# A layer norm that only centres, a bf16 copy of x in DRAM, and transposes on TensorE, in an attention and expert kernel on eight cores

### What is the reference?

```python
# x: (2, 4096, 4096) f32
x = x + _layernorm(attn(_layernorm(x), Wq, Wk, Wv, Wo))      # sigmoid attention, window 512
x = x + _layernorm(ffn(_layernorm(x), base_W, router_W, lora_A, lora_B))

def _layernorm(x, eps=1e-5):
    return (x - mean(x)) / sqrt(var(x) + eps)

def ffn(x, ...):
    base = x @ base_W.T
    probs = softmax(x @ router_W.T)                # 8 experts, top 2 kept
    rw = top_vals / sum(top_vals)
    mid = (x @ lora_A) * w_dense                   # w_dense: rw at the two experts, 0 elsewhere
    return base + (mid @ lora_B) * 2
```

### Which lines change?

The second norm no longer divides by its standard deviation ahead of the matmuls. ScalarE's one pass over a tile applies the first norm's scale and a bias that also takes the mean of x away; VectorE adds x in bf16, and the sum, which then has mean zero, goes as it is to `z_scratch` and to the transposes. The variance of the sum enters in two places: as the scale of the softmax's exponent, and as an eps of its own for each row in the final norm (`eps8`). x comes from a bf16 copy in DRAM, which GpSimd's queue makes during attention. TensorE transposes 128x128 blocks between the matmuls of groups 60 to 67, and ScalarE evicts them, eight blocks at a time, into `ln2T`. Three piece loads wait for later groups, and the order of work on VectorE and ScalarE is new.

```diff
+    xb_dram = nc.dram_tensor("xb_scratch", [TOWN, D], BF16, kind="Internal").ap()
-    xc = [sb(f"xc_{i}", (128, 512), F32, M1 + 15072 + 2048 * i) for i in range(3)]
+    xb = [sb(f"xb_{i}", (128, 2048), BF16, M1 + 15072 + 4096 * i) for i in range(2)]
...
# SyncE
+                def load_xb(t, hf):
+                    if t >= 1:
+                        sync.wait_ge(s_z, 2 * (t - 1) + hf + 1)
+                    sync.dma_start(out=xb[hf][:, :], in_=xb_dram[t * 128:(t + 1) * 128, 2048 * hf:2048 * hf + 2048]).then_inc(s_xb[hf], 16)
...
# GpSimd
+                    if h >= 8 and h % 2 == 0 and h < 24:
+                        t = (h - 8) // 2
+                        gpsimd.dma_start(out=xb_dram[t * 128:(t + 1) * 128, :], in_=x_ext[(t + 2) * 128:(t + 3) * 128, :]).then_inc(s_xbd, 16)
...
+                    if 36 <= g < 39:
+                        gpsimd.wait_ge(s_g, 65 + 2 * (g - 36))
                     load_piece(g)
...
# TensorE
+                def ln2_transposes(t, g):
+                    G = 4 * t + g
+                    tensor.wait_ge(s_z, 2 * t + g // 2 + 1)
+                    if G >= 2:
+                        tensor.wait_ge(s_lpe, G - 1)
+                    for k in range(8):
+                        mm = tensor.transpose(psT[2 + (G & 1)][:, k * 128:(k + 1) * 128], proj[:, t, (8 * g + k) * 128:(8 * g + k + 1) * 128], identB[:, :])
+                    mm.then_inc(s_lp, 1)
+
                 for n in range(4, 64):
                     for k in range(KT):
+                        if n >= 60 and k in (0, 16):
+                            ln2_transposes(n - 60, k // 8)
+                            ln2_transposes(n - 60, k // 8 + 1)
                         group_matmul(n, k)
...
-                    tensor.wait_ge(s_lt[t], 32)
+                    tensor.wait_ge(s_lpe, 4 * t + 4)
...
                 def base_first(t):
                     for k in range(KT):
+                        if t < 4 and k in (0, 16):
+                            ln2_transposes(t + 4, k // 8)
+                            ln2_transposes(t + 4, k // 8 + 1)
                         group_matmul(64 + t, k)
-                        if k == 15:
+                        if k == 23:
                             mid_transpose(t)
...
# VectorE
+                def residual(t, hf):
+                    cols = slice(2048 * hf, 2048 * hf + 2048)
+                    vector.wait_ge(s_xb[hf], 16 * (t + 1))
+                    vector.wait_ge(s_tn, 2 * t + hf + 1)
+                    vector.tensor_add(proj[:, t, cols], proj[:, t, cols], xb[hf][:, :]).then_inc(s_z, 1)
+
+                def z_stats(t, hf):
+                    vector.wait_ge(s_z, 2 * t + hf + 1)
+                    for j in range(4 * hf, 4 * hf + 4):
+                        op = vector.bn_stats(bnA[0][:, j, :], proj[:, t, 512 * j:512 * j + 512])
...
+                        vector.tensor_scalar(eps8[:, t:t + 1], mv[1][:, 1:2], EPS, EPS, ALU.add, ALU.mult)
+                        vector.tensor_scalar(ve8[:, t:t + 1], mv[1][:, 1:2], EPS, None, ALU.add).then_inc(s_v2, 1)
...
-                    vector.tensor_scalar(nm1[p][:, :], mx8[p][:, 0:1], -1.0, None, ALU.mult).then_inc(s_ga, 1)
+                    vector.wait_ge(s_rs2, t + 1)
+                    vector.tensor_scalar(nm1[p][:, :], mx8[p][:, 0:1], r2s[:, t:t + 1], -1.0, ALU.mult, ALU.mult).then_inc(s_ga, 1)
...
+                    small_1(t)
+                    if t == 7:
+                        gate_a(0)
                     if t >= 1:
...
+                        early = t - 1 if t < 4 else 2 * t - 5
+                        z_stats(early // 2, early % 2)
+                    if t == 7:
+                        gate_b(0)
+                        gate_a(1)
+                    residual(t, 0)
+                    residual(t, 1)
+                    if 4 <= t < 7:
+                        z_stats(t - 2, 0)
+                gate_b(1)
...
# ScalarE
+                def evict_base(t):
+                    scalar.wait_ge(s_sp0[t], 16)
+                    evict(64 + t)
...
+                def centre(t):
                     scalar.wait_ge(s_ve1, t + 1)
                     scalar.activation(out=ve[0][:, :], in_=ve[0][:, :], func=AF.Ln).then_inc(s_ln1, 1)
                     scalar.wait_ge(s_ln1, t + 1)
...
+                    scalar.activation(out=nmr[0][:, :], in_=nm[0][:, :], func=AF.Identity, scale=rs[0][:, :], bias=nmx8[:, t:t + 1]).then_inc(s_bi1, 1)
+                    scalar.wait_ge(s_bi1, t + 1)
                     for hf in range(2):
...
-                        scalar.dma_start_transpose(out=ln2T[:, 16 * hf:16 * hf + 16, t * 128:(t + 1) * 128], in_=proj[:, t, 2048 * hf:2048 * hf + 2048]).then_inc(s_lt[t], 16)
-
+                        cols = slice(2048 * hf, 2048 * hf + 2048)
+                        scalar.activation(out=proj[:, t, cols], in_=proj[:, t, cols], func=AF.Identity, scale=rs[0][:, :], bias=nmr[0][:, :]).then_inc(s_tn, 1)
+
+                def ln2_evict(t, g):
+                    G = 4 * t + g
+                    scalar.wait_ge(s_lp, G + 1)
+                    scalar.activation(out=ln2T[:, 8 * g:8 * g + 8, t * 128:(t + 1) * 128], in_=psT[2 + (G & 1)][:, :], func=AF.Copy).then_inc(s_lpe, 1)
+
+                def gate_scale(t):
+                    scalar.wait_ge(s_v2, t + 1)
...
+                for t in range(3, 7):
+                    evict(56 + t)
+                    ln2_evict(t - 3, 0)
+                    ln2_evict(t - 3, 1)
+                    centre(t)
+                    gate_scale(t - 3)
+                    ln2_evict(t - 3, 2)
+                    ln2_evict(t - 3, 3)
```

More of the change, by code:

```diff
@@ L113, in build_program @@
     nmr = [sb(f"nmr_{i}", (128, 1), F32, MISC + 992 + 32 * i) for i in range(2)]
-    nmr8 = sb("nmr8", (128, NT), F32, MISC + 1056)
-    M1 = MISC + 1088
+    mx8t = sb("mx8t", (128, NT), F32, MISC + 1056)
+    nmx8 = sb("nmx8", (128, NT), F32, MISC + 1088)
+    eps8 = sb("eps8", (128, NT), F32, MISC + 1120)
+    ve8 = sb("ve8", (128, NT), F32, MISC + 1152)
+    M1 = MISC + 1184
     xst = [sb(f"xst_{i}", (128, D), F32, RA + 16384 * i) for i in range(3)]
@@ L161, in build_program @@
     cfin = [sb(f"cfin_{i}", (128, 1), F32, M1 + 2112 + 32 * i) for i in range(2)]
-    rs1 = [sb(f"rs1_{i}", (128, 1), F32, M1 + 2176 + 32 * i) for i in range(2)]
+    r2s = sb("r2s", (128, NT), F32, M1 + 2176)
     ar_s = sb("ar_s", (128, KT, 136), BF16, M1 + 2272)
@@ L196, in build_program @@
         s_bsl = [sem("s_bsl0"), sem("s_bsl1")]
[L197 to L202, removed]
+        s_xbd = sem("s_xbd")
+        s_xb = [sem("s_xb0"), sem("s_xb1")]
+        s_mv1, s_ve1, s_ln1, s_rs1, s_bi1 = sem("s_mv1"), sem("s_ve1"), sem("s_ln1"), sem("s_rs1"), sem("s_bi1")
+        s_nmx, s_mx = sem("s_nmx"), sem("s_mx")
+        s_tn, s_z, s_zb, s_mv2, s_v2, s_ln2, s_rs2 = sem("s_tn"), sem("s_z"), sem("s_zb"), sem("s_mv2"), sem("s_v2"), sem("s_ln2"), sem("s_rs2")
+        s_sp0 = [sem(f"s_sp0_{i}") for i in range(NT)]
+        s_sp1 = sem("s_sp1")
+        s_lp, s_lpe = sem("s_lp"), sem("s_lpe")
         s_r, s_ga, s_ex, s_gv, s_mg, s_mt, s_mte = sem("s_r"), sem("s_ga"), sem("s_ex"), sem("s_gv"), sem("s_mg"), sem("s_mt"), sem("s_mte")
@@ L242, in _ @@
                     sync.dma_start_transpose(out=attn_T[:, h, :].rearrange("p (b r) -> p b r", b=NT), in_=bl[h & 1][:, :, :].rearrange("p b d -> p (b d)")).then_inc(s_at[h & 1], 16)
[L244 to L248, removed]
+                def load_xb(t, hf):
+                    if t >= 1:
+                        sync.wait_ge(s_z, 2 * (t - 1) + hf + 1)
+                    sync.dma_start(out=xb[hf][:, :], in_=xb_dram[t * 128:(t + 1) * 128, 2048 * hf:2048 * hf + 2048]).then_inc(s_xb[hf], 16)
                 def spill(t, hf):
-                    sync.wait_ge(s_z, 8 * t + 4 * hf + 4)
-                    sync.dma_start(out=z_dram[t * 128:(t + 1) * 128, 2048 * hf:2048 * hf + 2048], in_=proj[:, t, 2048 * hf:2048 * hf + 2048]).then_inc(s_sp[hf], 16)
+                    sync.wait_ge(s_z, 2 * t + hf + 1)
+                    sync.dma_start(out=z_dram[t * 128:(t + 1) * 128, 2048 * hf:2048 * hf + 2048], in_=proj[:, t, 2048 * hf:2048 * hf + 2048]).then_inc(s_sp1 if hf else s_sp0[t], 16)
+                sync.wait_ge(s_xbd, 16 * NT)
                 sync.wait_ge(s_g, 48)
+                load_xb(0, 0)
+                load_xb(0, 1)
                 for t in range(NT):
[L256 to L261, removed]
+                    for hf in range(2):
+                        if t + 1 < NT:
+                            load_xb(t + 1, hf)
+                        spill(t, hf)
                 for t in range(NT):
@@ L313, in _ @@
                 gpsimd.wait_ge(s_g, 120)
-                gpsimd.wait_ge(s_sp[0], 16 * NT)
-                gpsimd.wait_ge(s_sp[1], 16 * NT)
+                for t in range(NT):
+                    gpsimd.wait_ge(s_sp0[t], 16)
+                gpsimd.wait_ge(s_sp1, 16 * NT)
                 for t in range(NT):
@@ L484, in _ @@
                 base_first(0)
```

(164 more changed lines are left out.)

### What does the profiler show before the change?

The page is one execution under the profiler, slowest core; times in us unless marked ns, Lnnn a source line. Parts: engine busy times, 40 slices in busy tenths (PEclk is TensorE's granted clock), DMA queues, the critical chain, the costliest instruction groups (busy, mean ns, idle before and its releaser), DMA issues.

```text
span 1833.3 us, 27696 instructions; the slowest of 8 cores (1813.3 to 1833.3 us)
## 1 busy us (share of the span) xinstructions
PE 1632.0 (89%) x9568; PEld 859.7 (47%) x9568; DVE 725.2 (40%) x2000; ACT 609.5 (33%) x1031; POOL 75.7 (4%) x147
## 2 busy tenths in 40 slices
PE   2799999999999999899999999941679999999990
PEld 1556566666666666544444444420344444444440
DVE  3554566776767766511010101453641101001154
ACT  3865555555555555410000000121320000000144
POOL 0000000000000000000000000000000000000011
PEclk9999999999999999999999999985789999999995
DMA  9974344345334344644455434899865532455298
GB/s 252 269 221 76 53 76 70 65 68 78 65 66 80 59 68 78 101 59 84 75 92 92 68 57 78 181 210 173 202 141 95 95 58 53 80 95 95 46 257 271
DMA packets 107496, 201.66 MB, mean 110 GB/s; under 512 B 72160, under 2 KB 74720, under 8 KB 91872
## 3 DMA queue, kind: packets, MB, share of 16 engines
q0 software_dynamic: 18400, 113.35, 35.7%
q1 hardware_dynamic: 54240, 76.83, 15.0%
q10 hardware_dynamic: 34720, 9.70, 3.4%
HBM read 262.87 MB, written 25.17 MB: 157 GB/s over the span
## 4 chain that ended last, share of the span: by engine, by line
PE 73%; DMA 13%; ACT 4%; ACTq 4%; DVE 3%; issue 2%; DVEq 0%; POOL 0%; SPq 0%; POOLq 0%
PE ps_all L399 36%; PE ps_all L340 24%; PE ps_all L387 5%; PE ps_all L371 5%; DMA piece<-wo_l 4%; DMA out<-ostage 4%; ACTq L792 4%; PE ps_all L351 2%; DMA wkv<-wkv_l 2%; DMA xc<-x_ext 1%; ACT proj L790 1%; DVE proj L628 1%; ACT ln1T L731 1%; ACT ostage L863 1%; PE ps_all L331 1%
## 5 line engine op out<-in xcount | busy, mean ns | idle before, releaser
L340 PE MATMUL ps_all<-ln1T,wq 128*128 128x512 bf16 x2048 | 504.6, 380 | 0.0
L399 PE MATMUL ps_all<-piece,ln2T 128*128 128x512 bf16 x2048 | 461.0, 383 | 35.1 <-ACT proj L772 34.2
L399 PE MATMUL ps_all<-piece,attn_T 128*128 128x512 bf16 x2048 | 450.8, 382 | 27.3 <-ACT proj L772 18.5
L586 DVE BATCH_NORM_STATS2 bnp<-proj 128x6 f32<-128x512 bf16 x128 | 87.8, 692 | 678.0 <-ACT proj L772 678.0
L744 ACT ACTIVATE sig<-ps_all,kb 128x512 bf16<-128x512 f32 x384 | 263.1, 687 | 243.3 <-PE ps_all L371 242.2
L399 PEld LDWEIGHTS ps_all<-piece,ln2T 128*128 128x128 bf16 x2048 | 201.2, 99 | 280.6 <-issue 47.3
L399 PEld LDWEIGHTS ps_all<-piece,attn_T 128*128 128x128 bf16 x2048 | 200.8, 98 | 274.2 <-issue 39.6
L772 ACT ACTIVATE proj<-ps_all 128x512 bf16<-128x512 f32 x128 | 75.6, 596 | 706.4 <-PE ps_all L399 354.7
L340 PEld LDWEIGHTS ps_all<-ln1T,wq 128*128 128x128 bf16 x2048 | 200.3, 98 | 162.7 <-issue 1.3
L371 PE MATMUL ps_all<-qT,krT 128*128 128x256 bf16 x768 | 144.7, 273 | 2.0 <-ACT sig L744 2.0
L387 PEld LDWEIGHTS ps_all<-v_sb,sig 128*128 128x128 bf16 x1536 | 100.3, 98 | 31.2 <-issue 2.2
(11 more groups left out here) (78 smaller groups left out, 746.7 us busy)
## 6 DMA issues: line engine op xcount, KB each, us to landing
wq<-wq_l POOLq DMA_DIRECT2D x32, 1024.0 KB, 10.1
piece<-wo_l POOLq DMA_DIRECT2D x32, 1024.0 KB, 15.4
piece<-base_l POOLq DMA_DIRECT2D x32, 1024.0 KB, 17.5
xst<-x_ext SPq DMA_DIRECT2D x24, 1024.0 KB, 16.0
xc<-x_ext SPq DMA_DIRECT2D x64, 256.0 KB, 5.1
out<-ostage SPq DMA_DIRECT2D x32, 512.0 KB, 8.0
z_scratch<-proj SPq DMA_DIRECT2D x16, 512.0 KB, 5.2
zst<-z_scratch POOLq DMA_DIRECT2D x32, 256.0 KB, 7.8
```

What stands on the lines that cost most here:

```text
L340: mm = tensor.matmul(ps[6 + (U & 1)][:, :], wq[h & 3][:, k, :], ln1T[:, k, 512 * half:512 * half + 512], start=(k == 0), stop=(k == KT - 1))
L399: mm = tensor.matmul(GB[n % 4][:, :], src[:, k, t * 128:(t + 1) * 128], piece[g % 7][:, k % 8, :], start=(k == 0), stop=(n < 64 and k == K ...
L586: vector.bn_stats(bnp[:, t, s, :], proj[:, t, s * OC:(s + 1) * OC]).then_inc(s_st, 1)
```

### How fast was the old version?

| what | value |
|---|---|
| median of three runs | 1837.62 us (1835.51 to 2104.22) |
| profiled execution, its own time | 1834.89 us |
| span of its slowest core | 1833.3 us (cores 1813.3 to 1833.3) |
| PE busy | 1632.0 us, 89% |
| DVE busy | 725.2 us, 40% |
| ACT busy | 609.5 us, 33% |
| mean granted TensorE clock, die 0 and die 1 | 0.959 and 0.960 |

### What happened to the run time?

The kernel now needs 4.1% less time.

The changed kernel takes 1761.76 us against 1836.57 us of the kernel before, a ratio of 0.9589 (95% interval 0.9554 to 0.9625). Ratios leave out executions in which a die ran at a lower clock, medians do not, so a ratio here is not always the quotient of the two medians. The profiled execution took 1757.67 us; its slowest core has a span of 1756.1 us, 77.2 us less than before.

The account below looks back on a forecast made before the run. In the stretch, waits and a lowered clock, not TensorE, were taken as the bound. Matrix work 124 + transposes 16 + late gate and clock 18 = 158 us instead of 238, gaining 80 us: 1757 us, range 1738 to 1785.

Parts of the forecast that it names:

- TensorE is not the limit in the stretch: From the first product's last eight groups into the second product, waits on f32 x, second ScalarE pass and DMA transposes bound.
- a wait of 29.93 us: Wait on ACTq in the old kernel's stretch, counted in the chain of x chunks, second ScalarE pass and DMA transposes.
- The stretch lasts 238.0 us: Old kernel, from groups resuming at 1154.78 us to the second slab, taken to begin at 1392.82 us.
- The matmul term: Stretch's matrix work at full clock: 7.25 groups, eight base groups with rider and eight router passes, about 124 us.
- the 114 us of stalls and lowered clock: Part of the old kernel's 238.0 us stretch beyond about 124 us of matrix work at full clock.
- Transposes on TensorE cost about 16 us: In the changed stretch, 256 added TensorE transposes, about 2 us per 32, 16 us in all.
- A tile takes 9 to 12 us: Changed stretch, per row tile: statistics, centring, residual add and four evictions take some 9 to 12 us.
- The residual add: Per row tile in the changed stretch: 0.425 us per 512 bf16 columns, at most 3.4 us a tile.
- 15 to 20 us for a late gate and the clock: Allowance in the changed stretch for VectorE reaching the first gate late and for the clock; 18 us in the sum.
- The bf16 copies have slack beside attention: Copies of x run beside attention, where wq loads (10.1 us for one) have slack.
- The rest behind the stretch does not change: After the stretch, the last 345 us of TensorE work and the closing stores stay as they were.
- The strongest way to lose: ScalarE's fixed order waits in a circle with TensorE and VectorE, copies delay wq: about 1850 us; slower overall given 0.03.

### Why was the prediction right?

The prediction was 1757 us with 1738 to 1785 us; 1761.76 us was measured. The forecast gain was 80 us; the measured one is 74.8 us by the medians and 77.2 us by the spans of the two profiles.

The main cause of the outcome: in the stretch between the last eight groups of the first product and the second slab, TensorE stood idle for 90.5 us before and for 11.9 us after. The idle time came from what each row tile had to pass on its way to TensorE: f32 x loads, for which VectorE waited 50.5 us, a second ScalarE pass, and DMA transposes whose issues held ScalarE for 75 to 84 us. The change removes the pass and the DMA transposes and shortens the waits for x to 8.3 us, and each of the three mattered. With the DMA transposes put back on ScalarE alone the kernel took 1819.71 us (60 us more by the ratios to the kernel before), with x in f32 alone 1812.05 us (55 us more), with the second pass and its statistics alone 1795.43 us (36 us more). With three weight loads early again it took 1773.04 us (14 us more, not clear of the noise). The first three alone add to 151 us, twice the gain of 75 us. So a part put back also lengthens what the other parts had left short, and none is worth a fixed number of microseconds by itself; undoing the largest one gives back four fifths of the gain.

Point by point:

- *TensorE is not the limit in the stretch, the chain of f32 x loads, the second pass and DMA transposes is.* Right of the kernel before, and the runs that undo one part each show all three. After the change TensorE is busy for 92% of the stretch. How the transposes cost was not seen: the forecast counted a wait of 29.93 us, while the chain of waits (what each step had waited for, followed back from the end) names ScalarE's queue there, and the engine is held in each of sixteen issues. In the kernel before, putting three weight loads off took the 30 us issue away on every core, and the time fell only by 11 us; VectorE still waited 43.1 us for x, and ScalarE still stood 33.2 us ahead of its pass. When SyncE issued the transposes in the changed kernel, that engine was held instead, the x loads behind it came late (49.9 us of waits), and the kernel took 1793.88 us (35 us more).
- *The stretch lasts 238.0 us.* This step failed. At the start of group 72 (1384.67 us) the chain of waits runs through a weight load of 10.66 us and shows only the end of that group, so group 73 at 1392.82 us was taken for it. The stretch was 229.9 us; the 8.1 us too many are, but for 0.3 us, one group with the small matmul that ends it (7.12 us) and a wait for weights (0.71 us). The matmul term counted the right eight groups, so the 114 us of stalls and lowered clock were 106.
- *Transposes on TensorE cost about 16 us.* Sixteen of them take 0.89 us where the granted clock is full, so 256 take 14.3 us. Right. The Trainium skill, page "VectorE: DVE Perf Modes", section "The three transpose paths", gives a 128x128 bf16 transpose 390 ns on TensorE and 1309 ns by DMA. The order agrees here for the step itself, with smaller figures on both sides: in a row of sixteen the step on TensorE is 0.89 us / 16 = 0.056 us, and the shortest issue of a DMA transpose of sixteen blocks took 1.33 us, or 0.083 us a block. ScalarE's evictions, 1.02 us for eight blocks, come on top of TensorE's step.
- *A tile takes 9 to 12 us.* Right on average: the eight row tiles begin their pass of the first norm 8.0 to 14.6 us apart, 10.6 us in the mean (from 1161.98 to 1236.45 us), and the fourth to the seventh 9.6 to 10.4 us (1192.70, 1202.30, 1212.71, 1223.13 us in ScalarE's order). Before, the second pass, the last step ahead of the transposes, came every 25.2 us (from 1184.69 to 1360.83 us). The residual add, bounded by 3.4 us a tile, took 2 x 1.225 = 2.45 us.
- *15 to 20 us for a late gate and the clock.* About 3 us too much for the 18 us in the sum, and partly for another reason. The gate cost 1.09 us on TensorE. What was left of the stretch was 153.0 - 124 - 14.3 = about 15 us: a stall of 7.96 us, when the second tile's x landed late (its load is issued only when the add of the first tile has freed the buffer, and then took 13.18 us), some shorter ones, and a granted clock of 0.89 from 1154 to 1200 us. That the gain came out so near is partly luck: the stretch before was 8 us shorter than forecast and the stretch after 5 us shorter (153 against 158 us), and the two errors nearly cancel (80 against 77 us).
- *The bf16 copies have slack beside attention.* Right: the stretch begins 0.6 us later than before.
- *The rest behind the stretch does not change.* Right: from the second slab to the end it lasts 448.6 us before and 447.7 us after.
- *The strongest way to lose was a circle of waits at 20 us a tile.* It did not occur; even with the second pass put back, a tile took 14.8 us.

What stays open: the parts were undone one at a time, so how two of them go together was not measured. With f32 x, the bytes, the shorter buffers and the slower add (38.7 us in place of 19.6 us) changed together. With the DMA transposes put back, their issues held ScalarE longer (93 to 141 us on the eight cores) than in the kernel before. The new order of work on VectorE and ScalarE was not undone by itself, so what it is worth is not shown.

### What carries over to other kernels?

Where several waits feed one path in each tile, undo each part alone before giving it a price: the single prices here add to twice the gain, and putting three loads off in the old kernel gave 11 us of a 75 us gain. A DMA issue in the order of a computing engine takes time of that engine (75 to 84 us of ScalarE's here); look for the queue's name in the chain, not only for the transfer's landing. Before a stretch is measured on the chain of waits, count its groups in the order of time; the chain can pass by a boundary.

### What did the runs show of the hardware?

- The issue of a DMA transpose of 128x2048 bf16 held the engine that issued it: medians of 3.0 to 3.6 us on ScalarE in the kernel before, from 1.33 up to 30.8 us; medians of 5.0 to 5.5 us on SyncE, each with an x load and a store issued ahead of it, up to 29.8 us. In the kernel before, SyncE's transposes of half that size during attention were issued in 1.23 us (median).
- Beside weight loads it was longest: with three loads put off, the longest issue fell from 28 to 31 us to 8.5 to 9.8 us.
- A page of the Trainium skill, "Advanced Engine Details and Errata", section "X-Bar Transpose (TRN2)", says that transposes by DMA are as fast as other DMAs. No run here measures the rate of a transpose alone. Half a tile is 524 KB, which over the shortest issue of 1.33 us would be 394 GB/s and over the 5.0 to 5.5 us on SyncE about 100 GB/s, with other transfers under way. In 40 us filled by two issues on ScalarE the DMA engines moved 72 GB/s at a share of 1.32, while the changed kernel's stretch moved 155 GB/s at 0.63.
